# ScalarE's evacuation of built adjacency counts walks the destination pairs innermost instead of the source blocks

## The chip, the cores and the metric

One core of a Trainium2 chip runs the kernel. The metric is the device time of one execution in microseconds (us), lower is better. The kernel before takes 1832.5 us, the median of three runs (1830.52 to 1837.26).

## The reference

A graph layer with a residual layer norm over 6250 nodes of 256 features and 206,250 edges (each of 100,000 drawn edges in both directions, and a loop on each node), sorted by destination:

```python
h = feats * rsqrt(deg_out)[:, None]
m = segment_sum(h[src], dst) * rsqrt(deg_in)[:, None]
x = m @ W_gc + b_gc + (feats @ W_res + b_res)
y = x + moe_top2(x)            # 64 experts, 256 -> 512 (gelu) -> 256
g = batchnorm(y) * gamma + beta
out = layernorm(feats + g)
```

## The kernel before

The nodes are 49 blocks of 128. The kernel first multiplies the features by both weights and counts degrees (to about 284 us), then sums over the edges (284 to about 1100 us), then runs the experts and the two norms.

The change lies in the edge stage. For each block n of 128 destination nodes the kernel builds the dense matrix of edge counts, `counts[h]` with h = n % 2, as 128 partitions (source node within its block) by 49 source blocks by 128 destination nodes, and TensorE multiplies it with `parts`, the scaled features:

- `one_hots(n, i)` on VectorE (L1227 is the line of its helper) writes one-hot matrices for eighth i of the block: 8 pairs of destination nodes.
- `build(n, i)` on TensorE (L1000): 8 bf16 matmuls of 98 columns write the counts of these 8 pairs into two banks of PSUM, four pairs in each. In a bank the word of destination node w (0 to 7) and source block b stands at 49 w + b. Two such sets of two banks alternate.
- `evacuate(n, h, i)` on ScalarE (L752): one copy of 2 x 8 x 49 = 784 words per partition moves them from PSUM into the columns 16 i to 16 i + 15 of `counts[h]`, where the word of block b and destination node d stands at 128 b + d. It is counted as a cast, since `counts` is of the type fp32r.
- `add_up(n, h, q)` on TensorE (L1012): 49 matmuls of 512 columns in five pieces, q = 0 to 4. The weight of each is `counts[h][:, b, :]`, so the first piece can start only when all eight evacuations of the block are done.
- `make_x` on VectorE (L1411, L1413) takes the two sums out of PSUM.

All queues are written out by hand. TensorE's order for one block n: `add_up` q = 0, `build(n + 1, 0)` and `(n + 1, 1)`, q = 1, builds 2 and 3, q = 2, builds 4 and 5, q = 3, builds 6 and 7, q = 4 (9 or 10 matmuls, no build after it), then q = 0 of block n + 1. Every second block has small transposes (L1021) and scores (L1031) in between, the other the ranks (L1038 to L1041). ScalarE's order for one block: evacuations 0 to 7, with `turn_x` (L757) after evacuation 1 of one block and `gate_exp` (L761) after evacuation 1 of the next. The waits on the path:

```python
act.wait_ge(built, n * BPB + (i + OHB + 1))      # evacuate: build i is done
pe.wait_ge(evacuated, n * BPB + (i + 1))         # build: evacuation i - 2 is done
pe.wait_ge(evacuated, n * BPB + (BPB + 2))       # add_up q = 0: all of block n
```

At the start of the stage ScalarE also makes the upper halves of `parts` (L743, seven groups of 7 copies), one group after each of the evacuations 0, 2, 4 and 6 of block 0 and three behind the last; VectorE makes the lower halves from them (`lower_part`, L1334), and the first `add_up` waits for both.

Of the kernel before, what the change touches and what calls it, by code (L numbers as in the profile page):

```python
# [39 lines left out]
WN = 2  # L40
WB = 8
# [5 lines left out]
def gnn_kernel(nc, x, src, dst, W_gc, b_gc, W_res, b_res, Wg, bg, w1, b1, w2, b2, gamma, beta, out):  # L47
# [5 lines left out]
    NB = -(-N // P)  # L53
# [15 lines left out]
    WV = WN * NB  # L69
# [24 lines left out]
    with ExitStack() as ctx:  # L94
# [3 lines left out]
        def sem(name):  # L98
            return ctx.enter_context(nc.semaphore(name))
# [14 lines left out]
        with nc.sbuf_tensor("counts_r", [P, AW], F32R) as counts_r:  # L114

            counts = [counts_r[:, h * NB * P:(h + 1) * NB * P].rearrange("p (b n) -> p b n", b=NB) for h in range(2)]
        work = sb("work", [P, AW + OHW])

        def part(at, words):
# [170 lines left out]
        built_ps = [banks[:, 2 * s:2 * s + 2, :] for s in range(2)]  # L290
# [36 lines left out]
        onehot_ready, built, evacuated, summed, x_made, res_in = (  # L327
            sem("onehot_ready"), sem("built"), sem("evacuated"), sem("summed"), sem("x_made"), [sem("res_in0"), sem("res_in1")])
# [54 lines left out]
        def group(g):  # L383

            return (P, slice(g * BPG, (g + 1) * BPG)) if g < NFG else (TAIL, slice(NB - 1, NB))
# [250 lines left out]
        def _(act):  # L636
# [109 lines left out]
            def evacuate(n, h, i):  # L746

                if i == 0:
                    act.wait_ge(summed, n + 1)
                act.wait_ge(general_ready, 1)  # L750
                act.wait_ge(built, n * BPB + (i + OHB + 1))
                nc.scalar.copy(counts[h][:, :, i * WB * WN:(i + 1) * WB * WN].rearrange("p b (h w) -> p h w b", h=2),  # L752
                               built_ps[i % 2][:, :, 0:WB * WV // 2].rearrange("p h (w b) -> p h w b", b=NB)).then_inc(evacuated, 1)

            def turn_x(j, nb):
                act.wait_ge(x_turned, j + 1)
# [6 lines left out]
            def step(j, s):  # L763

                before_it = not isinstance(j, int) or j > 0
                for h in range(2):
                    for i in range(BPB):
                        evacuate(j * 2 + (h + 1), 1 - h, i)
                        if (h, i) == (0, 1) and before_it:
                            turn_x(j - 1, 2)  # L770
                        if (h, i) == (1, 1) and before_it:
                            gate_exp(j - 1, 1 - s, 2)

            with act.If(is_general > 0):
                for j in range(NPC):
                    upper_part(j)
                act.wait_ge(deg_clipped, 3)
                nc.scalar.activation(rs_in[:, 0:NB], degs[:, 1, :], ACT.Sqrt).then_inc(deg_root, 1)
                for i in range(BPB):
                    evacuate(0, 0, i)  # L780
            with act.Else():
                for i in range(BPB):
                    evacuate(0, 0, i)
                    if i % 2 == 0:
                        upper_part(i // 2)
                for j in range(BPB // 2, NPC):
                    upper_part(j)
# [76 lines left out]
            for g in range(NFG + 1):  # L864
                q, b = group(g)
# [816 lines left out]
```

## Time and profile before

| what | value |
|---|---|
| median of three runs | 1832.5 us |
| the profiled execution | 1821.3 us, its span 1819.5 us |
| TensorE busy / ScalarE busy / VectorE busy | 84% / 54% / 60% of the span |
| granted TensorE clock, mean | 0.929 of full speed |
| edge stage at its steady rate | 331 to 1097 us |

Busy time is the time in which an engine has an instruction in work. The ends of matmuls are modelled and neighbouring matmuls overlap, so a matmul's length (some 0.40 us for 512 columns) is longer than the distance to the next one. The span covers the first to the last instruction, and the profiled execution is the one run that all rows below come from.

### The profile page before, as it was taken

The page shows a single profiled execution, that of the slowest core. Times are in us where ns is not written, and L with a number is a line of the kernel's source. Part 1 is how long each engine was busy: PE and PEld are TensorE (multiplying, and loading weights), DVE is VectorE, ACT ScalarE, POOL GpSimd, SP SyncE. Part 2 cuts the span into 40 slices and gives each one's busy share as a digit, 9 for nine tenths or more (in the row PEclk, how much of TensorE's full clock was granted, in tenths as well). Part 3 has the DMA queues.
Part 4 walks back from the last instruction along what each step waited for, and adds up shares of the span by engine and source line. Part 5 has one row for each costly group of instructions (what it writes and reads, how often), then busy time and mean ns, then how long its engine had stood idle before and what let it go on. Part 6 is the DMA issues. An engine that isn't in the chain of part 4 may idle for free.

```text
span 1819.5 us, 43623 instructions
## 1 busy us (share of the span) xinstructions
PE 1527.6 (84%) x11580; PEld 1259.2 (69%) x11581; DVE 1098.2 (60%) x2369; ACT 974.4 (54%) x1579; POOL 514.4 (28%) x449
## 2 busy tenths in 40 slices
PE   5685765999999999999999995888999998999442
PEld 4564554777777777777777773777888777888342
DVE  7674988776777767777677673233333333333485
ACT  1343638777777777777777772333333333333237
POOL 2657520011121111211112112434544444444100
PEclk9897885999999999999999997999999999999756
DMA  7201118000000000000000001677666556655664
GB/s 250 84 28 45 61 61 294 13 13 24 12 20 15 12 23 12 12 23 12 23 12 12 23 9 42 209 244 228 196 203 206 179 167 197 211 185 184 229 209 141
DMA packets 163727, 187.47 MB, mean 103 GB/s; under 512 B 33876, under 2 KB 131959, under 8 KB 163522
## 3 DMA queue, kind: packets, MB, share of 16 engines
q1 hardware_dynamic: 143666, 149.93, 25.8%
q0 software_dynamic: 18144, 35.99, 6.4%
q10 hardware_dynamic: 1872, 1.02, 0.2%
q8 instruction: 19, 0.31, 0.1%
q14 instruction: 26, 0.21, 0.0%
HBM read 140.63 MB, written 51.34 MB: 106 GB/s over the span
## 4 chain that ended last, share of the span: by engine, by line
PE 54%; issue 13%; SPq 9%; ACT 7%; DVE 7%; DMA 4%; POOL 2%; DVEq 1%; another core or an unknown queue 1%; ACTq 1%; POOLq 0%
PE banks L1012 27%; PE banks L1000 8%; PE banks L1131 7%; PE banks L1122 5%; ACT counts_r L752 5%; DVE work L1227 2%; SPq L500 2%; PE banks L920 2%; POOL work L561 2%; PE banks L901 2%; SPq L492 1%; DMA ytab<-work,lt 1%; PE banks L1031 1%; PE banks L1104 1%
## 5 line engine op out<-in xcount | busy, mean ns | idle before, releaser
L752 ACT CAST counts_r<-banks 128x784 fp32r<-128x784 f32 x392 | 584.3, 1597 | 201.5 <-PE banks L1000 195.2
L1012 PE MATMUL banks<-parts_r,counts_r 128*128 128x512 f32 x2401 | 618.1, 403 | 25.9 <-ACT counts_r L752 21.9
L1012 PEld LDWEIGHTS banks<-parts_r,counts_r 128*128 128x128 f32 x2401 | 435.1, 189 | 129.7 <-issue 46.0
L1227 DVE TENSOR_TENSOR work<-edge,iota_two 128x1024 bf16<-128x1024 bf16 (+1 forms) x784 | 437.0, 624 | 86.3 <-PE banks L1000 75.2
L595 POOL DMA_INDIRECT lists<-entry,slot x98 | 115.3, 1177 | 690.3 <-DVEq L1468 639.9
L1131 PE MATMUL banks<-big,work 128*128 x992 | 247.1, 392 | 23.2 <-ACT work L819 19.2
L1122 PE MATMUL banks<-work 128*128 128x128 f32 x1984 | 248.7, 279 | 2.4 <-issue 0.7
L1122 PEld LDWEIGHTS banks<-work 128*128 128x128 f32 x1984 | 235.2, 195 | 9.1 <-issue 8.7
L1131 PEld LDWEIGHTS banks<-big,work 128*128 128x128 f32 x992 | 179.7, 191 | 60.5 <-issue 37.0
L1000 PEld LDWEIGHTS banks<-work 128*128 128x128 bf16 x3136 | 156.2, 99 | 82.1 <-issue 73.7
L1000 PE MATMUL banks<-work 128*128 128x98 bf16 x3136 | 194.1, 210 | 21.6 <-DVE work L1227 9.6
L810 ACT COPY work<-banks 128x256 f32<-128x256 f32 x125 | 46.6, 373 | 294.2 <-PE banks L1104 239.6
L1572 DVE COPY work<-work 128x1024 f32 x125 | 89.1, 713 | 166.2 <-issue 83.6
L615 POOL DMA_INDIRECT work<-xtab,lt x125 | 125.6, 1005 | 218.4 <-issue 143.6
L819 ACT ACTIVATE work<-banks,b1T 128x128 f32<-128x128 f32 x496 | 141.8, 369 | 83.0 <-issue 74.3
L1579 DVE TENSOR_TENSOR work<-banks,big 128x256 f32<-128x256 f32 x124 | 52.7, 425 | 205.3 <-PE banks L1131 169.7
L1227 DVE TENSOR_TENSOR work<-src_lo,iota_two 128x2048 bf16<-128x2048 bf16 x101 | 138.5, 1371 | 57.9 <-PE banks L901 32.8
L628 POOL DMA_INDIRECT ytab<-work,lt x124 | 133.4, 1076 | 98.3 <-DVE work L1581 61.5
L901 PE MATMUL banks<-work 128*128 128x49 bf16 x1616 | 66.6, 195 | 61.2 <-DVE work L1227 40.2
L901 PEld LDWEIGHTS banks<-work 128*128 128x128 bf16 x1616 | 59.5, 103 | 80.9 <-DVE work L1227 52.1
L920 PE MATMUL banks<-res_mem,xTp 128*128 128x256 f32 x392 | 109.8, 429 | 0.1
L920 PEld LDWEIGHTS banks<-res_mem,xTp 128*128 128x128 f32 x392 | 79.6, 213 | 10.9
(206 smaller groups left out, 1134.5 us busy)
## 6 DMA issues: line engine op xcount, KB each, us to landing
work<-in_L_gnn_w_dram SPq DMA_DIRECT2D x64, 512.0 KB
big<-in_L_gnn_w_dram SPq DMA_DIRECT2D x64, 512.0 KB
ytab<-zeros SPq DMA_DIRECT2D x1, 12416.0 KB
big<-in_L_gnn_b_dram SPq DMA_DIRECT2D x64, 128.0 KB
restab<-big SPq DMA_DIRECT2D x7, 896.0 KB, 4.1
big<-xtab SPq DMA_DIRECT2D x7, 896.0 KB
res_mem<-restab SPq DMA_DIRECT2D x24, 256.0 KB, 2.7
xtab<-pair_mem SPq DMA_DIRECT2D x24, 256.0 KB, 2.2
```

Of the source, the lines that this page charges most:

```text
L595: pool.indirect_dma_start(lists, bass.IndirectOffsetOnAxis(ap=slot[0:valid, s, b, k:k + 1], axis=0), entry[0:valid, s, b, k, :], None, bou ...
L615: pool.indirect_dma_start(xg[:, s % RING, :], None, xtab, bass.IndirectOffsetOnAxis(ap=lt[:, s % RING, 0:1], axis=0)).then_inc(xg_in[s % R ...
L628: pool.indirect_dma_start(ytab, bass.IndirectOffsetOnAxis(ap=lt[:, s, 1:2], axis=0), yo[:, s, :], None, bounds_check=2 * N - 1, oob_is_err ...
L752: nc.scalar.copy(counts[h][:, :, i * WB * WN:(i + 1) * WB * WN].rearrange("p b (h w) -> p h w b", h=2), built_ps[i % 2][:, :, 0:WB * WV // ...
L819: nc.scalar.activation(h1[:, s % 2, k, :], hT_ps[s % 2][:, k, :], ACT.Gelu, bias=b1T[:, k, ds(e, 1)]).then_inc(h1_ready, 1)
L901: last = pe.matmul(hist_ps, hist_lo[s][:, c // 2, :, c % 2], hist_hi[s][:, c // 2, :, c % 2], start=False, stop=False, skip_group_check=True)
L920: last = pe.matmul(prod_ps[s][:, m * D:(m + 1) * D], fT[s][:, k, :], Wx_s[:, k, m, :], start=(k == 0), stop=(k == K - 1))
L1000: last = pe.matmul(built_ps[i % 2][:, w // 4, at:at + WV], oh_lo[i % OHB][:, w // 2, :, w % 2], oh_v[i % OHB][:, w // 2, :, w % 2], start= ...
L1012: last = pe.matmul(agg_ps[h], counts[h][:, b, :], parts[:, b, :], start=(b == 0), stop=(b == NB - 1))
L1122: m = pe.matmul(hT_ps[s % 2][:, c, :], w1c[s % 2][:, k, c * P:(c + 1) * P], xT[:, s % 2, k, :], start=(k == 0), stop=(k == K - 1))
L1131: m = pe.matmul(y_ps[s % 2], h1[:, s % 2, k, :], w2s[:, ds(ws, 1), k, :].rearrange("p s d -> p (s d)"), start=(k == 0), stop=(k == HK - 1))
L1227: return dve.tensor_tensor(hot, digits.rearrange("p (c t) -> p c t", t=2).unsqueeze(2).to_broadcast([P, c, n, 2]), iota_two[:, 0:n, :].uns ...
```

## The change

The two access patterns of one copy are reordered. Both sides still name the same 784 words; only the order in which they are walked differs. Before, the innermost step goes over the 49 source blocks: PSUM is read word after word, and each word written lies 512 bytes behind the one before. After, the innermost step goes over the 8 destination nodes: each word read lies 49 words (196 bytes) behind the one before, and eight words are written next to each other before the next run of eight begins 512 bytes on. All engines keep their instructions, their order and their waits.

```diff
-                nc.scalar.copy(counts[h][:, :, i * WB * WN:(i + 1) * WB * WN].rearrange("p b (h w) -> p h w b", h=2),
-                               built_ps[i % 2][:, :, 0:WB * WV // 2].rearrange("p h (w b) -> p h w b", b=NB)).then_inc(evacuated, 1)
+                nc.scalar.copy(counts[h][:, :, i * WB * WN:(i + 1) * WB * WN].rearrange("p b (h w) -> p h b w", h=2),
+                               built_ps[i % 2][:, :, 0:WB * WV // 2].rearrange("p h (w b) -> p h b w", b=NB)).then_inc(evacuated, 1)
```

## Rows read from the trace of the kernel before

**Rows 1.** The page, its head and busy time by engine.

```profile
span 1819.5 us, 43623 instructions
PE 1527.6 (84%) x11580; PEld 1259.2 (69%) x11581; DVE 1098.2 (60%) x2369; ACT 974.4 (54%) x1579; POOL 514.4 (28%) x449
```

**Rows 2.** Busy us by stretch: start:end, length, engines, granted clock, DMA share, GB/s.

```profile
284.00:331.00 47.00, 26.66 (x178) 20.05 (x177) 39.29 (x88) 43.32 (x66) 3.95 (x8) 0.62 0.66 217
331.00:1097.00 766.00, 741.50 (x5702) 585.92 (x5701) 560.45 (x1416) 569.83 (x422) 108.17 (x92) 1.00 0.05 16
400.00:1000.00 600.00, 580.25 (x4461) 458.41 (x4460) 443.88 (x1125) 448.57 (x333) 88.92 (x76) 1.00 0.06 16
```

**Rows 3.** Groups by line, 400 to 1000 us: busy us, mean ns | idle before.

```profile
L1012 PE MATMUL banks<-parts_r,counts_r 128*128 128x512 f32 x1803 | 461.5, 401 | 18.1 <-ACT counts_r L752 18.1
L752 ACT CAST counts_r<-banks 128x784 fp32r<-128x784 f32 x296 | 441.6, 1599 | 154.4 <-PE banks L1000 149.7 <-issue 0.3
```

**Rows 4.** The line of the evacuation, whole span: min/median/max ns, and who waited.

```profile
L752 ACT CAST counts_r<-banks x392: 1475/1593/1660, 284.7 to 1096.2; 128x784 fp32r<-128x784 f32 x196
...
who waited for it (us, times):
  PE banks L1012: 21.9, 44
```

**Rows 5.** The chain that ended last, over one block's edge: start, us, what.

```profile
601.98 2.37 PE banks L1012 x10
604.34 0.99 PE banks L1000 x16
...
605.35 0.04 ACT counts_r L752
...
606.72 1.59 ACT counts_r L752
608.31 0.12 issue
608.43 1.66 PE banks L1012 x6
```

**Rows 6.** Timeline, 604 to 626 us: start, us, instructions [idle before, releaser].

```profile
604.18 0.97 PE L1000 MATMUL banks<-work 128*128 128x98 bf16 x16
604.98 2.32 PE L1012 MATMUL banks<-parts_r,counts_r 128*128 128x512 f32 x9
605.35 2.94 ACT L752 CAST counts_r<-banks 128x784 fp32r<-128x784 f32 x2 [0.88 <-PE banks L1000]
608.43 2.57 PE L1012 MATMUL banks<-parts_r,counts_r 128*128 128x512 f32 x10 [1.13 <-ACT counts_r L752]
610.84 0.93 PE L1000 MATMUL banks<-work 128*128 128x98 bf16 x16
611.43 2.99 ACT L752 CAST counts_r<-banks 128x784 fp32r<-128x784 f32 x2 [3.13 <-PE banks L1000]
618.99 6.10 ACT L752 CAST counts_r<-banks 128x784 fp32r<-128x784 f32 x4 [1.10 <-PE banks L1000]
619.15 2.55 PE L1012 MATMUL banks<-parts_r,counts_r 128*128 128x512 f32 x10
622.49 2.32 PE L1012 MATMUL banks<-parts_r,counts_r 128*128 128x512 f32 x9
625.22 2.58 PE L1012 MATMUL banks<-parts_r,counts_r 128*128 128x512 f32 x10 [0.41 <-ACT counts_r L752]
```

**Rows 7.** ScalarE's groups by line and shape, whole span: busy us, mean ns | idle.

```profile
L665 ACT COPY big<-banks 128x512 f32<-128x512 f32 x33 | 19.2, 581 | 51.7 <-PE banks L920 23.5 <-DMA work<-dstpad,row_w 16.1 <-remote 11.9
L660 ACT COPY xTp<-banks 128x256 f32<-128x256 f32 x49 | 18.3, 373 | 36.5 <-PE banks L911 23.1 <-remote 8.3 <-issue 4.4
L757 ACT COPY xTp<-banks 128x512 f32<-128x512 f32 x24 | 15.2, 635 | 3.1 <-PE banks L1021 3.1
```

**Rows 8.** Timeline at the start of the edge stage.

```profile
284.75 1.50 ACT L752 CAST counts_r<-banks 128x784 fp32r<-128x784 f32 x1 [2.45 <-PE banks L1000]
...
299.72 2.83 ACT L752 CAST counts_r<-banks 128x784 fp32r<-128x784 f32 x2
299.85 2.86 DVE L1334 SCALAR_TENSOR_TENSOR parts_r<-big,rs_out,parts_r 128x256 fp32r<-128x256 f32 x7 [1.50 <-ACT parts_r L743]
302.34 2.90 ACT L743 ACTIVATE parts_r<-big,rs_out 128x256 fp32r<-128x256 f32 x7
...
309.35 2.86 DVE L1334 SCALAR_TENSOR_TENSOR parts_r<-big,rs_out,parts_r 128x256 fp32r<-128x256 f32 x7 [1.22 <-ACT parts_r L743]
```

**Rows 9.** The lower halves of `parts` on VectorE: who waited for whom there (us, times).

```profile
  DVE parts_r L1334: 5.9, 5
```

**Rows 10.** Waits, 400 to 1000 us: engine line <- releaser: total us, times, longest.

```profile
DVE work L1227 <- PE banks L1000: 58.0, 43, 2.9
...
PEld banks L1000 <- DVE work L1227: 4.0, 21, 0.3
```

## The prediction

> **What bounds the kernel now.** I read the page first, to see which engine fills the span: TensorE at 84%, ScalarE at only 54% [rows 1]. A share over the whole span says little, so I read the edge stage by itself. From 331 to 1097 us TensorE is busy 741.5 of 766 us at the full granted clock, ScalarE 569.8 [rows 2]. So TensorE bounds the stage and stands still for 24.5 us of it. Next, what ends those pauses: almost all are `add_up` waiting for the evacuation, 18.1 of the 19.75 us that TensorE idles between 400 and 1000 us [rows 2, 3], and 21.9 us in 44 waits over the whole span [rows 4]. The reader is to see that ScalarE, idle a quarter of the stage, is still what TensorE waits for once in each block.
>
> The chain of waits shows where. Builds 6 and 7 end, evacuations 6 and 7 run one behind the other (605.35 to 608.31), and 0.12 us later the next block's first `add_up` starts [rows 5]. Beside them TensorE has only the 9 matmuls of piece q = 4, which end at 607.30 [rows 6]. The two evacuations take longer than that cover. In the other kind of block four evacuations run without a pause (618.99 to 625.09), the last two behind the ones that the earlier builds had left, and the wait is 0.41 us [rows 6].
>
> **What one evacuation costs.** Before: median 1593 ns for 784 words per partition [rows 4]. ScalarE's copies that are word after word on both sides take 581 ns for 512 words and 373 for 256 [rows 7]: 208 ns for 256 words, so 0.81 ns a word and 165 ns fixed, by which 784 words take 802 ns. The evacuation thus pays a surplus of about 795 ns, doubling what each word costs. Its read is word after word like that of the other copies; what differs is the write, 512 bytes from word to word (and the type fp32r; L743 writes that type in 2.90 us for seven 256-word copies, 0.41 us each back to back, so the type costs no doubling [rows 8]). I put the surplus on the strided write.
>
> After: the write comes in runs of eight words, the read has the stride of 196 bytes. No instruction of the trace reads PSUM on ScalarE with such a stride, so its cost is bounded. Lower end: the read is free and the write in runs is as good as a plain one, 802 ns; the one plain copy that runs inside this stage takes 635 ns where the same shape took 581 outside [rows 7], 9% more, so 802 to 875 ns. Upper end: the strided read costs a surplus as the strided write did, or more; twice the surplus gives 802 + 2 x 795 = 2390 ns. I take 850 ns: the read side delivers words to an engine that takes one per 0.81 ns, and the rows show a surplus on the write side only. This is the least certain number here, and the rivals below are its other values.
>
> The Trainium skill speaks against it: its page "Advanced Engine Details and Errata", section Memory Cachelines, gives SBUF lines of 16 bytes and PSUM lines of 8 bytes, and wants every two consecutive elements contiguous in PSUM for best throughput. For the write, rows agree with the page, as 512-byte steps go with the doubled cost; no row shows the read. By the page the surplus would move from the write to the read, and the sum would be near zero.
>
> **The terms, at 850 ns.**
> 1. The steady blocks. Evacuations 6 and 7 would end at 605.35 + 2 x 0.85 = 607.05 instead of 608.31. TensorE can go on without a wait about 0.16 us ahead of the modelled end of the piece before it, as build 0 does at 610.84 when the piece before ends at 611.00 [rows 6]; here that is 607.14. With 0.12 us for the signal [rows 5] the evacuation lets go at 607.17: the wait of 1.13 us is gone but for a few hundredths. In the other kind of block evacuations 4 and 5 no longer hold up 6 and 7: the last build is over before the piece q = 4 begins at 622.49, its evacuation then ends near 623.5, and the piece's matmuls last to 624.81. So all 44 waits go: 21.9 us. Each also gives back the 0.16 us overlap, 44 x 0.16 = 7.0 us. Sum **-29 us**.
> 2. The start. Here ScalarE works without a pause on 8 evacuations and 49 upper halves, and VectorE's lower halves wait for it, 5.9 us in 5 waits [rows 9], the last of them at 309.35 [rows 8]; TensorE waits for VectorE. Eight evacuations at 0.7 us less (1.42 to about 0.75 from start to start) give ScalarE 5.6 us; VectorE can use no more than its waits. I take **-5 us** (0 to -5.9, since TensorE has the lower clock here, 0.62 [rows 2], and its rise need not move).
> 3. The rest. VectorE's and GpSimd's instructions are the same. A shorter block raises VectorE's share of 400 to 1000 us from 444/600 [rows 2] to 444/576, 77%; it now waits 58 us there for builds [rows 10], which covers that. Everything after the stage starts earlier by the same amount, 0. Freer write ports might speed TensorE's reads: 10 matmuls of `add_up` take 2.55 us beside four evacuations at 619.15 and 2.57 at 608.43 with ScalarE idle [rows 6], so 0.
>
> Sum: -34 us. The profiled execution's 1821.3 us (1.8 us outside the span) becomes 1787; it was 11.2 us below the median of 1832.5, so the median becomes **1798.5 us**. By the ends of the terms (-22 without the overlap and the start, -40 with all of the 24.5 us) and 5 us of scatter this case alone gives 1788 to 1815.
>
> **The rivals.**
> - *The read takes over the surplus* (the page's rule, as a mechanism of this kernel): evacuations stay at about 1.6 us, every wait stays. For it: 196 bytes is a jump per word, as 512 was. Against: no row shows a cost of reading. If it differs by 0.05 us, two to four evacuations per block and 48 blocks give 5 to 10 us: 1832, 1823 to 1840. This is also the rival in which the change moves the cost without removing it.
> - *The strided read costs more than the write did* (slower): it decides from 1.6 us per evacuation on, because ScalarE is then the bound. A block on ScalarE is 3.13 us from the last evacuation of one block to the first of the next [rows 6], eight evacuations, and some 0.4 us for its other two copies, against 600/36.8 = 16.3 us per block now (1803 matmuls / 49 = 36.8 blocks [rows 3]). At one and a half times the surplus, 1.99 us, with starts 0.08 us closer than that, it is 3.13 + 8 x 1.91 + 0.4 = 18.8: 2.5 us more in each of 48 blocks, 120 us, **1953 us**; at twice the surplus 22.0, 2106. For it: the runs of eight turn the pattern 98 times instead of 16. Against: it would need reads of PSUM to be dearer than writes of SBUF, and no row hints at that.
> - *VectorE becomes the bound*: the block's edge closes, but builds wait for one-hots. For it: TensorE's builds already wait for VectorE 21 times between 400 and 1000 us, if only 4.0 us [rows 10]. Against: the 58 us that VectorE waits for TensorE. Half the gain of the first term would go: -20 us, 1813.
>
> **How the numbers follow.** Chances: the forecast 0.53, VectorE takes half 0.07, the read takes the surplus over 0.24, the read costs more 0.16. The likeliest gives 1798.5. The range 1785 to 1840 takes in the forecast, the VectorE case and the unchanged case (0.84 together, less their tails), and leaves out the slow one. About 0.5%, 9 us, is what a measurement here can tell from no change. Faster by more: 0.53 + 0.07 and none of the rest to speak of, as a read a little cheaper than the write was is offset by tails, 0.60; the unchanged case gives most of same, 0.22; slower 0.18.
>
> **What would show it.** Evacuations of 800 to 880 ns prove the cost step; 1475 to 1660 the first rival; above that the second. `add_up` waiting for the evacuation less than 3 us in all shows the first term, TensorE busy over 99% between 400 and 1000 us with it; block 48 should end about 34 us earlier. VectorE's lower halves waiting under 1.5 us show the second. If evacuations are short and TensorE now waits on L1227, VectorE took the gain. The forecast is wrong if the read has a price: everything hangs on that one duration, and values between 0.9 and 1.5 us would give a part of the gain, since evacuations 6 and 7 just fit under piece q = 4 at 0.85.

## The result, and the profile after

The kernel after takes 1769.16 us (median of 10 runs, 1762.37 to 1778.94) against 1827.07 us before (10 runs): a ratio of 0.9682, 95% interval 0.9649 to 0.9714, or 52 to 64 us less. Its profiled execution has a span of 1766.0 us, 53.5 less than that of before. The forecast had the direction and the price of an evacuation, but only a little over half of the gain: 34 us.

The page of the kernel after, head and busy time, as in [rows 1]:

```profile
span 1766.0 us, 43623 instructions
PE 1503.7 (85%) x11580; PEld 1258.8 (71%) x11581; DVE 1089.9 (62%) x2369; ACT 693.3 (39%) x1579; POOL 518.3 (29%) x449
```

ScalarE's busy time fell by 281 us and the span by a fifth of that. Busy time by stretch, with columns as in [rows 2]:

```profile
284.00:331.00 47.00, 29.53 (x212) 23.07 (x211) 43.12 (x95) 34.67 (x68) 3.93 (x8) 0.73 0.66 217
331.00:1045.00 714.00, 713.20 (x5643) 579.12 (x5642) 552.95 (x1409) 298.24 (x418) 113.16 (x91) 1.00 0.06 17
400.00:1000.00 600.00, 599.36 (x4732) 486.47 (x4732) 464.87 (x1189) 250.41 (x351) 97.28 (x78) 1.00 0.06 18
```

TensorE is now busy for 599.36 of 600 us, 99.9% instead of 96.7%. The groups of that stretch, as in [rows 3], and the evacuation's own line, as in [rows 4]:

```profile
L1012 PE MATMUL banks<-parts_r,counts_r 128*128 128x512 f32 x1911 | 479.6, 400 | 0.6 <-ACT counts_r L752 0.6
...
L752 ACT CAST counts_r<-banks 128x784 fp32r<-128x784 f32 x312 | 238.7, 817 | 350.2 <-PE banks L1000 335.2 <-issue 14.4 <-remote 0.6
```

```profile
L752 ACT CAST counts_r<-banks x392: 785/816/827, 284.7 to 1047.0; 128x784 fp32r<-128x784 f32 x196
...
who waited for it (us, times):
  PE banks L1000: 4.3, 2
  PE banks L1012: 0.6, 1
```

An evacuation takes 816 ns instead of 1593, and the wait of `add_up` for it is 0.6 us in all instead of 21.9. In the same 600 us TensorE did 1911 matmuls of `add_up` instead of 1803, which is 39.0 blocks instead of 36.8: 15.4 us a block, down from 16.3. The last evacuation starts at 1047.0 instead of 1096.2 us. So 49 us of the gain arise by the end of the edge stage, 15 more than the 34 that the forecast had there.

One block's edge on the timeline, TensorE and ScalarE, against [rows 6]:

```profile
611.90 0.93 PE L1000 MATMUL banks<-work 128*128 128x98 bf16 x16
...
612.65 2.55 PE L1012 MATMUL banks<-parts_r,counts_r 128*128 128x512 f32 x10
615.04 0.91 PE L1000 MATMUL banks<-work 128*128 128x98 bf16 x16
615.62 1.53 ACT L752 CAST counts_r<-banks 128x784 fp32r<-128x784 f32 x2 [1.60 <-issue]
615.77 4.59 PE L1012 MATMUL banks<-parts_r,counts_r 128*128 128x512 f32 x19
620.21 0.92 PE L1000 MATMUL banks<-work 128*128 128x98 bf16 x16
```

The last two evacuations end at 617.15, while piece q = 4 still runs, and its 9 matmuls and the 10 of the next block's q = 0 are one row: no pause between them.

What TensorE spends on each step of a block shows where the other 15 us came from. I took, for every steady block, the distance from the start of a group's first matmul to the start of the next group's first matmul, and the mean over 46 or 47 blocks. (The builds' steps hold the small transposes, scores and ranks that stand behind them.) Four kernels stand side by side; the last two are experiments described below.

| step, mean us | before | after | last_two | first_six |
|---|---|---|---|---|
| edge: q = 4, then q = 0 | 5.213 | 4.478 | 4.459 | 5.336 |
| builds 0, 1 | 1.019 | 1.017 | 1.013 | 1.010 |
| builds 2, 3 | 1.209 | 1.178 | 1.205 | 1.169 |
| builds 4, 5 | 0.822 | 0.742 | 0.814 | 0.743 |
| builds 6, 7 | 0.877 | 0.772 | 0.888 | 0.771 |
| q = 1, 2, 3 together | 7.192 | 7.196 | 7.191 | 7.195 |
| block | 16.331 | 15.384 | 15.570 | 16.224 |

From before to after the edge gives 0.735 us a block, the builds give 0.216, and the pieces q = 1 to 3 give nothing. Times 48 blocks that is 35.3 and 10.4 us, and 45.5 by the last row, which holds all steps.

### The profile page after: what moved, and what is told of

Read it like the earlier page. It is cut to its first block, busy times and chain, and to the rows that moved or that the text cites. A ratio compares the mean times of both kernels' runs of the same rounds, so it can differ in the third digit from the quotient of the medians.

```text
span 1766.0 us, 43623 instructions
## 1 busy us (share of the span) xinstructions
PE 1503.7 (85%) x11580; PEld 1258.8 (71%) x11581; DVE 1089.9 (62%) x2369; ACT 693.3 (39%) x1579; POOL 518.3 (29%) x449
## 4 chain that ended last, share of the span: by engine, by line
PE 63%; issue 9%; DVE 8%; SPq 7%; DMA 4%; ACT 3%; another core or an unknown queue 2%; POOL 2%; DVEq 1%; ACTq 1%; POOLq 0%
PE banks L1012 32%; PE banks L1000 8%; PE banks L1131 8%; PE banks L1122 7%; DVE work L1227 3%; POOL work L561 2%; SPq L500 2%; PE banks L1104 2%; PE banks L901 1%; PE banks L920 1%; PE banks L1031 1%; SPq L492 1%; ACT big L858 1%; SPq L427 1%
## 5 line engine op out<-in xcount | busy, mean ns | idle before, releaser
L1012 PE MATMUL banks<-parts_r,counts_r 128*128 128x512 f32 x2401 | 604.5, 401 | 1.6 <-issue 1.0
L752 ACT CAST counts_r<-banks 128x784 fp32r<-128x784 f32 x392 | 300.4, 816 | 430.9 <-PE banks L1000 414.2
L595 POOL DMA_INDIRECT lists<-entry,slot x98 | 121.9, 1244 | 634.0 <-DVEq L1468 585.4
L1000 PE MATMUL banks<-work 128*128 128x98 bf16 x3136 | 185.1, 210 | 18.7 <-DVE work L1227 9.2
```

The lines of the kernel that those rows point to most:

```text
L595: pool.indirect_dma_start(lists, bass.IndirectOffsetOnAxis(ap=slot[0:valid, s, b, k:k + 1], axis=0), entry[0:valid, s, b, k, :], None, bou ...
L1000: last = pe.matmul(built_ps[i % 2][:, w // 4, at:at + WV], oh_lo[i % OHB][:, w // 2, :, w % 2], oh_v[i % OHB][:, w // 2, :, w % 2], start= ...
L1012: last = pe.matmul(agg_ps[h], counts[h][:, b, :], parts[:, b, :], start=(b == 0), stop=(b == NB - 1))
```

## The experiments

The theory after the result (theory 1 below): the edge's wait costs more than its record, and builds 5 and 7 wait too, each for the evacuation two before it, since there are two sets of PSUM banks. The rivals: all of it hangs on the edge (theory 2); or scattered writes slow TensorE's own reads, so that every cheaper evacuation helps wherever it stands (theory 3).

**last_two: only evacuations 6 and 7 are new.** The order is chosen by i:

```diff
+                order = "p h b w" if i >= 6 else "p h w b"
-                nc.scalar.copy(counts[h][:, :, i * WB * WN:(i + 1) * WB * WN].rearrange("p b (h w) -> p h b w", h=2),
-                               built_ps[i % 2][:, :, 0:WB * WV // 2].rearrange("p h (w b) -> p h b w", b=NB)).then_inc(evacuated, 1)
+                nc.scalar.copy(counts[h][:, :, i * WB * WN:(i + 1) * WB * WN].rearrange("p b (h w) -> " + order, h=2),
+                               built_ps[i % 2][:, :, 0:WB * WV // 2].rearrange("p h (w b) -> " + order, b=NB)).then_inc(evacuated, 1)
```

> Only evacuations 6 and 7 of each block walk the destination nodes innermost; 0 to 5 are as in the kernel before. The kernel after is about 54 us shorter than the one before in its profiled execution, 45 of them in the 48 steady blocks (0.94 us a block). Theory 1 (edge and buffers): 0.73 us a block comes from the last two evacuations, which the next sum waits for, and 0.2 us from builds 5 and 7, which wait for evacuations 3 and 5 to give back one of only two PSUM sets. Then this kernel gets the edge and not the builds: 35 us of the 45, with the builds' steps as long as before, and a wait of add_up on the evacuation below 3 us in all. Theory 2 (edge alone: all 0.94 us hang on what comes after the last build): 45 us, the same as the kernel after. Theory 3 (scattered writes slow TensorE's own reads, so each cheaper evacuation helps wherever it stands): two of eight, 11 us.

Measured: a median of 1781.54 us (four runs, 1757.51 to 1789.96) beside 1826.94 before (13 runs, 1789.31 to 1847.82). Whole times that scatter so far cannot tell 36 from 45 us, so the theories are judged by the steps of the profile. In the steady blocks, by the table, the edge is as short as in the kernel after and the builds' steps are as long as before: 0.761 us a block, 36.5 us in 48. `add_up` waits for the evacuation 0.7 us in 2 waits, as theory 1 has it. The rows at one edge (the lines stand one number higher here):

```profile
600.56 3.02 ACT L753 CAST counts_r<-banks 128x784 fp32r<-128x784 f32 x2 [0.17 <-PE banks L1001]
...
603.27 0.98 PE L1001 MATMUL banks<-work 128*128 128x98 bf16 x16
604.08 4.60 PE L1013 MATMUL banks<-parts_r,counts_r 128*128 128x512 f32 x19
...
608.52 0.92 PE L1001 MATMUL banks<-work 128*128 128x98 bf16 x16
```

Builds 6 and 7 take from 603.27 to 604.08, 0.81 us against 0.73 after: build 7 waits for evacuation 5, whose slow copy ends only at 603.58. The 36.5 us are those of theory 1, within 2 us; the proportional 11 us of theory 3 and the full 45 of theory 2 are both out.

**first_six: only evacuations 0 to 5 are new** (the same edit with `i < 6`).

> Evacuations 0 to 5 of each block walk the destination nodes innermost; 6 and 7 are as in the kernel before. Theory 1 (edge and buffers): the builds' pauses of 0.2 us a block go, but the two last evacuations, 1.6 us each, still end about 0.8 us after the cover of nine matmuls, so the edge stays within 0.1 us of what it was on average: 5 to 12 us of the 45 in the steady blocks, and some 3 us at the start. The recorded wait of add_up stays at 20 to 40 us. Theory 2 (edge alone): no gain but the start, under 4 us. Theory 3 (scattered writes slow TensorE): six of eight, 34 us.

Measured: 1823.11 us (median of 10 runs, 1809.40 to 1843.25) beside 1826.94 before (13 runs), no difference that these runs can tell. The builds' steps are those of the kernel after, and the edge is 0.12 us longer than before, a little more than the 0.1 expected; the builds 6 and 7 ahead of it are shorter by 0.11, which leaves ScalarE that much less time. The block gains 0.107 us, 5 us in 48.

```profile
610.87 0.91 PE L1001 MATMUL banks<-work 128*128 128x98 bf16 x16
611.50 2.96 ACT L753 CAST counts_r<-banks 128x784 fp32r<-128x784 f32 x2 [1.48 <-PE banks L1001]
611.60 2.33 PE L1013 MATMUL banks<-parts_r,counts_r 128*128 128x512 f32 x9
614.58 2.56 PE L1013 MATMUL banks<-parts_r,counts_r 128*128 128x512 f32 x10 [0.65 <-ACT counts_r L753]
```

```profile
  PE banks L1013: 26.8, 44
```

The second fence is the recorded wait of `add_up` on the evacuation over the whole span: 26.8 us, more than the 21.9 of before. Three quarters of the evacuations are cheap here and the kernel has nearly none of the gain; the last two alone have 36.5 of the 45.5 us. The two runs add up to less than the whole (41.6), since the builds' gain is lost again at an edge that still waits.

**block0_old: only block 0 as before** (the choice with `not (isinstance(n, int) and n == 0)`).

> Only the eight evacuations of block 0, at the start of the edge stage, are as in the kernel before. Theory 1: they are on the path there, through the upper halves of parts that queue behind them on ScalarE: the first block edge comes 4 us later than in the kernel after (at 327.8 instead of 323.9 us), VectorE's lower halves wait 5 to 6 us for ScalarE instead of about 2, and the steady blocks keep 15.38 us each. Rival: TensorE at its lower clock sets the start, and the first edge stays at 323.9 us; then the 4 us that it moved came from block 1's evacuations.

Measured: from the first evacuation to the first block edge (q = 4 of block 0) it takes 328.24 - 285.22 = 43.0 us, as before (327.82 - 284.75 = 43.1) and 3.9 more than after (323.88 - 284.75 = 39.1); a steady block takes 15.374 us. VectorE's lower halves wait 5.8 us for ScalarE, against 2.1 after. The row of the wait in this kernel, and in the kernel after:

```profile
  DVE parts_r L1335: 5.8, 5
```

```profile
  DVE parts_r L1334: 2.1, 3
```

So the start is worth 4 us, and it comes from block 0's own evacuations. The granted clock, 0.73 instead of 0.62 from 284 to 331 us, is not the cause: all of the 4 us stand already at the first `add_up`, and up to there both kernels have 0.50, the lower level. Before, then after:

```profile
306.72 4.60 PE L1012 MATMUL banks<-parts_r,counts_r 128*128 128x512 f32 x10 [2.02 <-issue]
```

```profile
302.67 4.21 PE L1012 MATMUL banks<-parts_r,counts_r 128*128 128x512 f32 x10 [1.00 <-issue]
```

How block 0's evacuations hold up the start is not separated: through the lower halves, as forecast, or through the first builds, which wait for an evacuation 6.7 us in three waits before and here, and 4.3 in two after.

**read_row: the same write, but PSUM read word after word.**

```diff
-                               built_ps[i % 2][:, :, 0:WB * WV // 2].rearrange("p h (w b) -> p h b w", b=NB)).then_inc(evacuated, 1)
+                               built_ps[i % 2][:, :, 0:WB * WV // 2].rearrange("p h (b w) -> p h b w", b=NB)).then_inc(evacuated, 1)
```

> The write is that of the kernel after (runs of eight words, 512 bytes apart), the read goes word after word through PSUM, so the counts land in the wrong places and the result is not the reference's; only the edge stage is read. Theory 1 (the read of PSUM at a stride of 196 bytes is free): evacuations take the same 816 ns as in the kernel after, within 10 ns. Theory 2 (the strided read has a small price that the kernel after still pays): 802 ns or less when alone and at least 30 ns less than the kernel after beside TensorE.

**both_jump: the write as before, and the read jumps too.** The edit stands against the kernel before:

```diff
-                               built_ps[i % 2][:, :, 0:WB * WV // 2].rearrange("p h (w b) -> p h w b", b=NB)).then_inc(evacuated, 1)
+                               built_ps[i % 2][:, :, 0:WB * WV // 2].rearrange("p h (b w) -> p h w b", b=NB)).then_inc(evacuated, 1)
```

> The write is that of the kernel before (every word 512 bytes behind the one before), the read jumps too, 32 bytes from word to word, so the counts land in the wrong places and the result is not the reference's; only the edge stage is read. Theory 1 (the surplus of 795 ns belongs to the write, reads of PSUM at a stride are free): 1590 ns, as in the kernel before, and 16.3 us a block. Theory 2 (read and write are each charged, but overlap, and the dearer one counts): also 1590 ns, which read_row then tells apart. Theory 3 (a jump on both sides adds up): 2 to 2.4 us, ScalarE becomes the bound and a block takes 19 to 22 us.

The evacuation's line in read_row, then in both_jump (min/median/max ns):

```profile
L752 ACT CAST counts_r<-banks x392: 790/816/825, 285.2 to 1047.5; 128x784 fp32r<-128x784 f32 x196
```

```profile
L752 ACT CAST counts_r<-banks x392: 1474/1594/1657, 294.1 to 1107.4; 128x784 fp32r<-128x784 f32 x196
```

Both kernels put the counts in the wrong places, so only their times are read. With the write in runs, a read at 196 bytes and a read word after word both take 816 ns. With the scattered write, a read that jumps 32 bytes and a read word after word take 1594 and 1593. The read's stride costs nothing that shows on ScalarE, alone or on top; the whole surplus is the write's. A block of both_jump takes 16.363 us, that of the kernel before.

**runs2: runs of two words** instead of eight.

```diff
-                nc.scalar.copy(counts[h][:, :, i * WB * WN:(i + 1) * WB * WN].rearrange("p b (h w) -> p h b w", h=2),
-                               built_ps[i % 2][:, :, 0:WB * WV // 2].rearrange("p h (w b) -> p h b w", b=NB)).then_inc(evacuated, 1)
+                nc.scalar.copy(counts[h][:, :, i * WB * WN:(i + 1) * WB * WN].rearrange("p b (h u w) -> p h u b w", h=2, u=4),
+                               built_ps[i % 2][:, :, 0:WB * WV // 2].rearrange("p h (u w b) -> p h u b w", u=4, b=NB)).then_inc(evacuated, 1)
```

> The walk is broken up: runs of two destination nodes (8 bytes) instead of eight are written, then the 49 source blocks, then the next two nodes; the read still jumps 196 bytes from word to word, and each run now starts after a jump. Theory 1 (the write is charged for each separate place it touches, at least 16 bytes at a time being free): two words per jump cost what two words after each other cost or a little more, 0.82 to 1.0 us an evacuation, and the whole kernel stays within 15 us of the one after. Theory 2 (the price is one surplus per run begun): 392 runs instead of 98 bring back half of the 795 ns surplus that 784 runs had, 1.2 us an evacuation, and the edge waits come back in part. Theory 3 (what was dear before was not the write but the length of the innermost loop): 49 blocks are not innermost here either, so 0.82 us.

```profile
L752 ACT CAST counts_r<-banks x392: 818/872/890, 285.6 to 1048.7; 128x784 fp32r<-128x784 f32 x196
```

872 ns: four times as many runs cost 56 ns more, where the last halving, from runs of two to single words, costs 721. So the surplus is not a price per run. The third theory, that 49 steps innermost are what is dear, expected 0.82 us here; 0.87 is near, but a long innermost walk is not dear by itself, as plain copies of 512 words take 581 ns [rows 7]. The whole kernel took 1759.05 us (one run), within the 15 us expected. A steady block takes 15.386 us, no more than with 816 ns: an evacuation of 872 still fits under piece q = 4.

**before_again: the kernel before once more.**

> The kernel before once more, with a profile. The kernel after was 4.5 us shorter behind the last block edge (719.9 against 724.4 us), where the change touches nothing. If that is scatter of the experts' stage, this profile shows 710 to 722 us there, as the other kernels of this study did (710 to 717); if the change reaches into that stage, 724 or more. The steady blocks should again take 16.33 us each and the recorded wait of add_up 20 to 24 us, if these are properties of the kernel and not of one execution.

The wait repeats (23.5 us in 44 waits), and so does the block (16.362 us). The stretch from the last edge to the end is 715.7 us (from 1106.08 to 1821.8), against 724.4 in the first profile of the same kernel. So the 4.5 us by which the kernel after was shorter there lie within the scatter. Ahead of the stage it is the same: the first evacuation starts at 284.7 us in one profile of the kernel before and at 294.0 in the other.

```profile
  PE banks L1012: 23.5, 44
```

## Why the prediction was wrong

**The price of an evacuation: right.** 850 ns was taken, within bounds of 802 and 875; it is 816. The surplus was put on the strided write, and read_row and both_jump show that. Both rivals that priced the read fell with that. The rule of the Trainium skill's page "Advanced Engine Details and Errata", section Memory Cachelines, for SBUF (lines of 16 bytes, full speed from two accesses to a line on) agrees with the runs but for 56 ns: eight words per place 816 ns, two 872, one 1593. What it says of PSUM, that every two consecutive elements should be contiguous, these reads of ScalarE do not bear out: 816 ns with and without the stride.

**The first term, the steady blocks, is the step that failed.** It was put at -29 us, and the profiles show -45.5. It failed in two places.

*A wait was under-priced.* I added 0.16 us to each recorded wait, and only for the 44 that name the evacuation. The edge at 604.98 shows what a wait costs: from the start of q = 4 to build 0 it takes 610.84 - 604.98 = 5.86 us [rows 6], after it takes 620.21 - 615.77 = 4.44 us. The difference is 1.42 us where the record says 1.13. At the next edge, where build 0 starts at 627.63, it is 627.63 - 622.49 - 4.44 = 0.70 where it says 0.41. So 0.29 us more go with each of these waits. After the change 19 matmuls start 4.44/19 = 0.234 us apart; the 9 of q = 4 would have let the next one start at 607.08, not 607.30, and the 10 behind the wait take 2.41 instead of 2.34. That is 0.22 before and 0.07 behind the wait. Over all 48 edges, 35.3 us against my 28.9.

The edge at 604.98 is also not one of two regular kinds, as the forecast read it. It is the longest of the 47 in that profile; the steady others take 5.05 to 5.15 us in one kind of block and 5.25 to 5.35 in the other. An ordinary neighbour of its kind:

```profile
572.36 2.32 PE L1012 MATMUL banks<-parts_r,counts_r 128*128 128x512 f32 x9
575.24 2.55 PE L1012 MATMUL banks<-parts_r,counts_r 128*128 128x512 f32 x10 [0.56 <-ACT counts_r L752]
577.64 0.93 PE L1000 MATMUL banks<-work 128*128 128x98 bf16 x16
```

From q = 4 to build 0 it takes 577.64 - 572.36 = 5.28 us, 0.84 more than after, where the record says 0.56: the surcharge is the same. At 604.98 evacuation 6 started 0.63 us after the end of build 6, instead of the usual 0.04; why stays open. The forecast's sum took the waits of all edges together and does not hang on it.

*The builds' waits were missing from the sum.* I read the waits that the profile lists for TensorE, and in the steady blocks it lists none of a build for an evacuation (the whole span has three, 6.7 us, all in the start). But `build(n, i)` waits until evacuation i - 2 is done, as the waits quoted above show, and at 1.6 us an evacuation this holds up build 7 in every block, and builds 3 and 5 in every second one: builds 2 and 3 take 1.209 us before and 1.178 after, builds 4 and 5 0.822 and 0.742, builds 6 and 7 0.877 and 0.772. Evacuation 3 of one block on the timeline, then builds 4 and 5 of that block in the chain of waits:

```profile
599.64 1.65 ACT L752 CAST counts_r<-banks 128x784 fp32r<-128x784 f32 x1
```

```profile
601.03 0.39 PE banks L1000 x8
601.42 0.02 issue
601.44 0.54 PE banks L1000 x8
```

Build 5 starts at 601.44, 0.15 us after the evacuation's end at 601.29, and that distance is the same in nearly every held-up build (0.143 to 0.148); after the change the evacuation is over 1.3 us or more ahead. The matmuls of build 4 start 0.05 us apart, and the first of build 5 starts 0.23 after the last of them. Such a pause is no longer than the modelled length of these matmuls (0.21 us), so it shows as 0.02 us or as nothing. last_two keeps these pauses and first_six loses them, so they belong to evacuations 0 to 5. They are worth 10.4 us of the difference between before and after.

**The second term, the start: right in size**, 4 us of the 5 forecast (block0_old). The sign named for it did not come: VectorE's lower halves still wait 2.1 us, not under 1.5, and they are not shown to be the only way there.

**The rest.** VectorE kept up, as forecast: builds wait 2.6 us for one-hots in 400 to 1000 us, and no half of the gain went there. TensorE's pieces q = 1 to 3 did not change with ScalarE's writes (7.192 and 7.196 us), as taken. The lower end of "this case alone" was added up wrongly: without pauses, with the overlap and the whole start, the terms give 24.5 + 7.0 + 5.9 = 37.4 us, not 40; the measured time lies below both.

Stage and start together give 49.5 us of the 58 between the medians (52 to 64 by the interval). The remaining 8 us have no cause shown: ahead of and behind the stage both kernels are the same, and two profiles of one kernel differ there by 9 us. The median that I started from, 1832.5 of three runs, was also 5 us above that of ten.

## What to carry to other kernels

When a copy is slow for its size, ask of each side separately how far apart consecutive words lie, and test the sides one at a time; here a jump of 512 bytes per word doubled the cost on the SBUF side (1593 against 816 ns), and jumps of 196 and 32 bytes were free on the PSUM side. When a producer that TensorE waits for gets faster, do not price the gain by the listed waits alone: measure a block from start to start, since here pauses shorter than a matmul's modelled length stood in no list, and each listed wait cost some 0.3 us more than it said. Before an edge is taken as the pattern, look at its neighbours: the one read here was the longest of 47. And the last copies before a consumer weigh most: two of eight held four fifths of the gain in the steady blocks.

## What the runs showed of the hardware that I had not expected

- ScalarE reads fp32 from PSUM at a stride of 196 bytes as fast as word after word: 816 ns for 784 words both ways.
- ScalarE's write into SBUF needs only two neighbouring words per place, places 512 bytes apart, to lose almost all of its surplus: 1593 ns with one word, 872 with two, 816 with eight.
- A stop of TensorE in a row of 512-column matmuls costs about 0.29 us more than the recorded idle time: 1.42, 0.84 and 0.70 us for recorded 1.13, 0.56 and 0.41.
